# Keys first, the query weight in four blocks, three VectorE orders, and two heads' products in turns

**Profiler page.** The page is one execution under the profiler, slowest core; times in us unless marked ns, Lnnn a source line. Parts: engine busy times, 40 slices in busy tenths (PEclk is TensorE's granted clock), DMA queues, the critical chain, the costliest instruction groups (busy, mean ns, idle before and its releaser), DMA issues.

```text
span 569.4 us, 7788 instructions
## 1 busy us (share of the span) xinstructions
PE 540.6 (95%) x2922; PEld 432.5 (76%) x2922; DVE 361.5 (63%) x732; ACT 273.2 (48%) x507; POOL 153.5 (27%) x178
## 2 busy tenths in 40 slices
PE   5999999999799999999999989989999999999997
PEld 2665666867688877789889868779987877777785
DVE  4588379968879995555475379878766343454400
ACT  4975303368757345553363464534245544563200
POOL 5140200220738014211111115300022433596000
PEclk9999899999999999999999999999999999999999
DMA  8440142170060130600420020301005341110001
GB/s 349 193 148 1 45 177 105 44 295 2 0 251 38 32 126 1 249 1 2 157 94 1 1 92 1 139 2 52 1 1 184 135 151 57 57 46 1 2 37 38
DMA packets 7381, 47.09 MB, mean 83 GB/s; under 512 B 816, under 2 KB 1072, under 8 KB 4272
## 3 DMA queue, kind: packets, MB, share of 16 engines
q1 hardware_dynamic: 7344, 46.59, 21.7%
HBM read 45.54 MB, written 1.05 MB: 82 GB/s over the span
## 4 chain that ended last, share of the span: by engine, by line
PE 60%; DVE 27%; ACT 7%; issue 4%; DMA 1%; SPq 0%; POOL 0%; DVEq 0%; ACTq 0%
PE bank L470 12%; PE bank L472 10%; PE bank L471 10%; PE bank L559 3%; PE bank L684 2%; DVE STG L1900 2%; PE bank L809 2%; PE bank L1022 2%; PE bank L1021 2%; PE bank L1020 2%; PE bank L772 2%; PE bank L733 2%; DVE CONST L1583 2%; DMA STG<-in_wq 1%; PE bank L481 1%
## 5 line engine op out<-in xcount | busy, mean ns | idle before, releaser
L2023 POOL TENSOR_SCALAR PW<-PW,CONST 128x256 f32<-128x256 f32 x64 | 30.0, 482 | 119.5 <-DVE CONST L1800 109.5
L1962 POOL TENSOR_TENSOR RING<-STG,RING 128x512 fp32r<-128x512 f32 (+1 forms) x27 | 31.7, 1200 | 78.2 <-DVE NX L1477 39.8
L1900 DVE TENSOR_TENSOR STG<-STG,bank 128x512 f32<-128x512 f32 x33 | 22.5, 682 | 33.1 <-ACT STG L1387 33.0
L1424 DVE TENSOR_TENSOR PTW<-bank,PTW 128x512 fp32r<-128x512 f32 x32 | 22.1, 690 | 32.8 <-ACT PTW L1091 32.8
L470 PE MATMUL bank<-XT,RING 128*128 128x512 f32 (+1 forms) x104 | 38.3, 368 | 2.3 <-DVE STG L1900 1.4
L1319 ACT ACTIVATE PW<-bank,CONST 128x256 f32<-128x256 f32 x32 | 15.2, 475 | 51.4 <-DVE CONST L1787 51.4
L1991 POOL TENSOR_SCALAR STG<-STG,CONST 128x512 f32<-128x512 f32 x24 | 19.6, 839 | 75.1 <-DVE CONST L1591 75.1
L471 PE MATMUL bank<-XT,RING 128*128 128x512 f32 (+1 forms) x104 | 37.2, 357 | 0.0
L472 PE MATMUL bank<-XT,RING 128*128 128x512 f32 (+1 forms) x104 | 37.1, 357 | 0.0
L684 PE MATMUL bank<-FCT,XT 128*128 128x512 f32 x128 | 31.5, 397 | 0.7 <-ACT HB L1225 0.5
L712 PE MATMUL bank<-PJT,HT 128*128 128x512 f32 x128 | 30.4, 394 | 0.3 <-issue 0.3
(11 more groups left out here) (311 smaller groups left out, 1601.3 us busy)
## 6 DMA issues: line engine op xcount, KB each, us to landing
STG<-in_queries SPq DMA_DIRECT2D x4, 2176.0 KB, 8.4
STG<-in_mlp SPq DMA_DIRECT2D x11, 704.0 KB, 4.2
STG<-in_values SPq DMA_DIRECT2D x4, 1280.0 KB, 6.3
STG<-in_fc SPq DMA_DIRECT2D x4, 1024.0 KB, 5.9
STG<-in_pj SPq DMA_DIRECT2D x4, 1024.0 KB, 4.9
STG<-in_fold_qk SPq DMA_DIRECT2D x1, 2048.0 KB, 12.1
STG<-in_fold_vo SPq DMA_DIRECT2D x1, 2048.0 KB, 7.4
WDF<-in_wd SPq DMA_DIRECT2D x2, 1024.0 KB, 7.6
```

Source lines behind the costliest of these rows:

```text
L1424: dve.tensor_tensor(dst, psum(x)[:, :] if src is None else src, high.bitcast(F32), ALU.subtract).then_inc(*freed(x))
L1900: dve.tensor_tensor(hh[k % 2], sg[k % 2], bank[bank_of[x] + 1][:, :], ALU.mult).then_inc(*freed(x))
L1962: last = pool.tensor_tensor(dst[:, s], raw[:, s], high[:, s].bitcast(F32), ALU.subtract)
L2023: last = pool.tensor_scalar(pw[:, b % 4, i, :], pw[:, b % 4, i, :], mxs[:, u + 4 + i:u + 5 + i], 1.0, ALU.mult, ALU.mult)
```

**Starting point.**

| what | value |
|---|---|
| median of three runs | 569.18 us |
| profiled execution: its own time, its span | 571.33 us, 569.4 us |
| TensorE busy | 540.6 us (95%) |
| VectorE busy | 361.5 us (63%) |
| ScalarE busy | 273.2 us (48%) |
| GpSimd busy | 153.5 us (27%) |
| TensorE busy tenths, first four slices of 14.2 us | 5 9 9 9 |
| DMA in the first slice | 349 GB/s |
| granted clock of TensorE, mean | 0.997 |

**Reference program.**

```python
x = x + xattn0(layernorm(x), ctx)   # 16 heads of 32, causal; k, v = ctx @ Wkv.T
x = x + attn0(layernorm(x))         # one head of 512, causal within 64 tokens
x = x + ffn0(layernorm(x))          # ternary weights, 512 -> 2048 -> 512, gelu
x = x + xattn1(layernorm(x), ctx)   # 16 heads, latent keys and values of 128, rope
x = x + mixer1(layernorm(x))        # a causal convolution over 8 rows, silu
x = x + ffn1(layernorm(x))          # gated, 8 low-rank experts, the best 2 of them
```

**Change tried.** The load of the context's keys goes first, the identity and the four token tiles next, then the query weight as four blocks of 128 output features (256 KB each) with the values' weight between. VectorE casts block 0 and makes its low part ahead of the token tiles' low parts, and the other blocks behind them; GpSimd makes the low parts of blocks 2 and 3. TensorE makes three of the key products and the tiles first, and asks for each group's scores right after its query product. ScalarE's copies of keys and values are spread between the queries and the exponentials. VectorE's order changes in three other places: the last softmax division goes ahead of a fold; the hidden layer's first statistics go ahead of one tile and the up scales; in the last group of the fourth block two folds are done in their own step, and a residual sum goes behind the context's low part. Last, `queries_in_context` issues two heads' three products alternately instead of one head after the other.

```diff
@@ psum_plan
+    front = [(("K", g), g) for g in range(G0)] + [(("T0", t), 4 + t) for t in range(T)]
...
@@ sync
+            sp.dma_start(KVRAW[:, 0:1024], a["kv0"][:, 0:1024]).then_inc(kv0_in, 16)
+            sp.dma_start(ident, a["consts"][:, 0:128]).then_inc(ident_in, 16)
+            for t in range(T):
                 sp.dma_start(x3[:, t, :], a["x"].rearrange("(t p) d -> t p d", p=P)[t]).then_inc(x_in[t], 16)
-            sp.dma_start(STG[:, 0:2048], a["wq"]).then_inc(wq_in, 16)
+            sp.dma_start(STG[:, 0:512], a["wq"][0]).then_inc(wq_in[0], 16)
+            sp.dma_start(KVRAW[:, 1024:1536], a["kv0"][:, 1024:1536]).then_inc(wv0_in, 16)
+            for m in range(1, KC):
+                sp.dma_start(STG[:, 512 * m:512 * (m + 1)], a["wq"][m]).then_inc(wq_in[m], 16)
...
@@ tensor
             queries0(0)
+            context_values0(2)
+            pe.wait_ge(consts_in, 16)
+            scores0(0)
             queries0(1)
-            scores0(0)
-            keys0(2)
+            context_values0(3)
+            scores0(1)
             queries0(2)
-            scores0(1)
-            keys0(3)
+            probs0_transposed(0)
             queries0(3)
-            probs0_transposed(0)
...
+            tokens0(3)
             pe.wait_ge(pj_summed, 4)
             o = begin(("wp",))
...
-            def queries_in_context(g, h):
+            def queries_in_context(g, i):
...
+                for n, (s, m) in enumerate(((0, 0), (0, 1), (1, 0))):
+                    for h in (2 * i, 2 * i + 1):
+                        r = slice(R1 * (h % 2), R1 * (h % 2) + R1)
+                        last = pe.matmul(psum(("qp", g, h))[:, :], kr[r, s, 2 * g + i, :], qr[r, m, i, :],
+                                         start=(n == 0), stop=(n == 2))
...
@@ scalar
             queries_out0(0)
+            key_blocks(1)
             value_blocks(1)
+            queries_out0(1)
             value_blocks(2)
-            queries_out0(1)
+            exp0(0)
             value_blocks(3)
+            queries_out0(2)
+            probs_out0(0)
+            key_blocks(2)
+            queries_out0(3)
+            exp0(1)
+            key_blocks(3)
...
@@ vector
+            query_high(0)
+            query_low(0)
             for t in range(T):
                 low_tile("T0", t, xt_high, t + 1)
+            for m in range(1, KC):
+                query_high(m)
+            query_low(1)
...
             softmax0_shift(3)
+            softmax0_divide(3)
             fold_low("Wqk", 1)
-            softmax0_divide(3)
...
-            low_tile("T2", 2, xt_high, 2 * T + 3)
-            up_scaled(2, 4)
...
             hidden_means(0)
+            low_tile("T2", 2, xt_high, 2 * T + 3)
             hidden_clipped(0)
             low_tile("T2", 3, xt_high, 2 * T + 4)
+            up_scaled(2, 4)
...
+            own = [(G1 - 1, 2), (G1 - 1, 3)]
...
-                                if y[0] == "wo2":
+                                if y[0] == "wo2" and y[1:] not in own:
...
-                        if n == NB * G1:
-                            add_to_x(("y3", G1 - 1, 1), 1)
-                            x_stats(1)
...
-                    elif x[0] != "wo2":
+                    elif x[0] != "wo2" or x[1:] in own:
                         fold_low1(x)
+                if n == NB * G1:
+                    add_to_x(("y3", G1 - 1, 1), 1)
+                    x_stats(1)
```

More of the change, by code:

```diff
@@ L55, in psum_plan @@
 def psum_plan():
-    order = [("T0", 0), ("T0", 1), ("K", 0), ("K", 1), ("T0", 2), ("T0", 3)] + [("V", p) for p in range(4)]
     S = lambda g: [("S", g, 0), ("S", g, 1)]
@@ L60, in psum_plan @@
     O = lambda g: [("O", g, 0), ("O", g, 1)]
-    order += [("q", 0), ("q", 1)] + S(0) + [("K", 2), ("q", 2)] + S(1) + [("K", 3), ("q", 3)] + PT(0) + S(2) + O(0)
-    order += [("Wqk", 0)] + PT(1) + S(3) + O(1) + [("Wqk", 1)] + PT(2) + [("Wqk", 2)] + O(2) + PT(3) + [("Wqk", 3)] + O(3)
+    front = [(("K", g), g) for g in range(G0)] + [(("T0", t), 4 + t) for t in range(T)]
+    front += [(("V", 0), 4), (("V", 1), 5), (("q", 0), 6), (("V", 2), 7), (("S", 0, 0), 0), (("S", 0, 1), 4), (("q", 1), 1)]
+    front += [(("V", 3), 6), (("S", 1, 0), 5), (("S", 1, 1), 0), (("q", 2), 4), (("PT", 0, 0), 1), (("PT", 0, 1), 7), (("q", 3), 6)]
+    front += [(("S", 2, 0), 2), (("S", 2, 1), 5), (("O", 0, 0), 0), (("O", 0, 1), 4)]
+    order = []
+    order += [("Wqk", 0)] + PT(1) + S(3) + O(1) + [("PT", 2, 0), ("Wqk", 1), ("PT", 2, 1), ("Wqk", 2)] + O(2) + PT(3) + [("Wqk", 3)] + O(3)
     order += [("TO", t) for t in range(T)] + [("y0", t) for t in range(T)] + [("Wvo", 0), ("Wvo", 1)]
@@ L81, in take @@
         bank_of[x], turn_of[x] = b, turns[b]
+    for x, b in front:
+        take(x, b)
     for n, x in enumerate(order):
-        take(x, n % 8)
+        take(x, (1, 7, 6, 3, 2, 5, 0, 4)[n % 8])
     for x, b in mixer_order() + mlp_order():
@@ L249, in perceiver_blocks @@
         x_in = [sem(f"x_in{t}") for t in range(T)]
-        consts_in, kv0_in, wq_in, wout_in, ssm_in = sem("consts_in"), sem("kv0_in"), sem("wq_in"), sem("wout_in"), sem("ssm_in")
+        consts_in, kv0_in, wv0_in, wout_in, ssm_in = sem("consts_in"), sem("kv0_in"), sem("wv0_in"), sem("wout_in"), sem("ssm_in")
+        ident_in = sem("ident_in")
+        wq_in = [sem(f"wq_in{m}") for m in range(KC)]
         fold0_in = [sem("fold_qk_in"), sem("fold_vo_in")]
@@ L326, in perceiver_blocks @@
         rt = CONST[:, 1344:1536].rearrange("p (k t e) -> p k t e", k=6, t=T)
-        wq = WQO[:, 0:4096].rearrange("p (s c n) -> p s c n", s=2, c=KC)
+        wq = WQO[:, 0:4096].rearrange("p (s m c n) -> p s m c n", s=2, m=KC, c=KC)
         wout = WQO[:, 4096:8192].rearrange("p (s c n) -> p s c n", s=2, c=KC)
@@ L401, in _ @@
         def _(sp):
-            sp.dma_start(x3[:, 0, :], a["x"].rearrange("(t p) d -> t p d", p=P)[0]).then_inc(x_in[0], 16)
-            sp.dma_start(KVRAW[:, :], a["kv0"]).then_inc(kv0_in, 16)
-            for t in range(1, T):
+            sp.dma_start(KVRAW[:, 0:1024], a["kv0"][:, 0:1024]).then_inc(kv0_in, 16)
+            sp.dma_start(ident, a["consts"][:, 0:128]).then_inc(ident_in, 16)
+            for t in range(T):
                 sp.dma_start(x3[:, t, :], a["x"].rearrange("(t p) d -> t p d", p=P)[t]).then_inc(x_in[t], 16)
-            sp.dma_start(CONST[:, 0:465], a["consts"]).then_inc(consts_in, 16)
-            sp.dma_start(STG[:, 0:2048], a["wq"]).then_inc(wq_in, 16)
+            sp.dma_start(STG[:, 0:512], a["wq"][0]).then_inc(wq_in[0], 16)
+            sp.dma_start(KVRAW[:, 1024:1536], a["kv0"][:, 1024:1536]).then_inc(wv0_in, 16)
+            for m in range(1, KC):
+                sp.dma_start(STG[:, 512 * m:512 * (m + 1)], a["wq"][m]).then_inc(wq_in[m], 16)
+            sp.dma_start(CONST[:, 128:465], a["consts"][:, 128:465]).then_inc(consts_in, 16)
             sp.dma_start(CONST[:, 896:1152], a["ssm"]).then_inc(ssm_in, 16)
@@ L412, in _ @@
             sp.dma_start(ROPE[:, :], a["kv1"][:, 4096:4608]).then_inc(kv1_in, 16)
-            sp.wait_ge(wq_split_rest, 1)
-            sp.wait_ge(wq_split, 1)
+            sp.wait_ge(wq_split_rest, 2)
+            sp.wait_ge(wq_split, 2)
             sp.wait_ge(wout_split, 1)
@@ L494, in context_values0, with tokens @@
                                            start=True, stop=True))
+            def tokens(t):
+                pe.wait_ge(normed, t + 1)
+                to_features("T0", t, lambda j: n0[:, t, P * j:P * (j + 1)])
             keys0(0)
             keys0(1)
+            keys0(2)
+            pe.wait_ge(ident_in, 16)
+            tokens(0)
+            keys0(3)
+            for t in range(1, T):
+                tokens(t)
+            pe.wait_ge(wv0_in, 16)
             context_values0(0)
[L499 to L502, removed]
             context_values0(1)
[L504 to L507, removed]
             for t in range(T):
@@ L510, in queries0 @@
             def queries0(m):
+                if m < 2:
+                    pe.wait_ge(wq_split, m + 1)
+                else:
+                    pe.wait_ge(wq_split_rest, m - 1)
                 o = begin(("q", m))
                 for k in range(KC):
-                    last = three(o[:, :], [wq[:, s, k, P * m:P * (m + 1)] for s in (0, 1)],
+                    last = three(o[:, :], [wq[:, s, m, k, :] for s in (0, 1)],
                                  [xt[:, s, k, :] for s in (0, 1)], k == 0, k == KC - 1)
@@ L585, in _ @@
             fold_qk(2, 2, KC)
+            fold_qk(3, 0, 1)
             probs0_transposed(3)
-            fold_qk(3, 0, 2)
+            fold_qk(3, 1, 3)
             values0(3)
@@ L591, in _ @@
                 to_features("TO", t, lambda j: otok[:, t, P * j:P * (j + 1)])
-            fold_qk(3, 2, KC)
+            fold_qk(3, 3, KC)
             pe.wait_ge(wout_split, 1)
@@ L744, in _ @@
             filled(("wp",), pe.matmul(o[:, 0:4], ones, parts[:, 4:8], start=True, stop=True))
-            tokens0(3)
             up0(2)
@@ L782, in queries @@
```

(61 more changed lines are left out.)

**Forecast.** TensorE was taken to bound the kernel, busy 540.6 of 569.4 us. Start 5, other orders 2 and output weights' fold 1 summed to 8 us saved, so 561.2 us, with 557.5 to 566.0 as the range.

**Outcome.** Run time stayed within half a per cent, up by 0.27%.

The changed kernel took 571.19 us (median of 7 runs) where the kernel before took 569.43 us in the same sitting (7 runs): a ratio of 1.0027, with a 95% interval of 1.0014 to 1.0040. The change makes the kernel slower by about 0.3%. The profiled execution took 571.94 us, its span is 570.0 us, 0.6 us more than that of before; TensorE was busy for 540.7 us, as before, VectorE for 368.2 us instead of 361.5, and TensorE's mean granted clock was 0.991 instead of 0.997. The profiled execution of the kernel before took 571.33 us, 1.9 us above its median, and that of the changed kernel 0.75 us above its own, so a lead read from the two profiles is about 1.2 us larger than the medians give.

What follows compares the result with a forecast made beforehand.

Steps and rivals of the forecast that it cites:

- The start gains 5 us: Kernel's start: first query product 3.5 us earlier, softmax some 5 us; with last division ahead of a fold, together 5 us.
- The other orders of VectorE gain 2 us in the hidden layer: Hidden layer: statistics no longer behind up scales remove the 1.8 us HB wait, a tile fills half a microsecond: 2 us.
- Two heads in turns gain nothing: Two heads' six products: nothing expected, since they already start in pairs and end 0.97 us after the first.
- The last group's folds gain 1 us: Output weights WO: folding them in their own step saves about 1 of TensorE's 1.6 us wait.
- a wait to be moved and nothing gained: Context tile ahead of a residual sum: probably only moves a wait to the next layernorm.
- The strongest way to the other side: ScalarE's key and value copies between exponentials stall four softmax groups by 2 to 3 us each: about 571 us; slower 0.04.

**Why the prediction was wrong.**

The prediction was 561.2 us, faster by 8 us; the kernel took 571.19 us and is 0.3% slower. The main cause is one line of the four parts: the up scales of tiles 2 and 3, moved behind the low part of tile 3 in VectorE's queue, where they run beside GpSimd's rounding and stand ahead of the low parts for which the down product waits. With that line alone put back the kernel took 564.47 us, 6.7 us less than the change as made and 1% faster than before; with the hidden layer's reordering alone put into the kernel before, that one took 575.57 us, 5.9 us more. The point-by-point account:

- *The start gains 5 us.* The lead at the first up product is 4.9 us (125.98 before, 121.09 after), but about 2 us of that are luck of the profiled execution of the kernel before, most of it by the clock: TensorE waited 1.9 us for the last softmax at 56 to 58 us, and its granted clock then fell to 0.50. With only the hidden layer's order changed, the same opening waited 1.8 us there, kept a clock of 1.00 and reached that product at 123.74. Against this the new start gains 2.7 us (2.9 and 3.5 us in the two other kernels that have it), so the term was too large: the first query product gained 2.3 us and not 3.5, the first softmax 3.2 us and not some 5.
- *The other orders of VectorE gain 2 us in the hidden layer.* This is the step that failed. The wait for the clipped hidden tile did go, from 1.8 to 0.5 us, and the lead grew to 7.4 us. But the prediction counted only what the up scales had stood in front of, and took them as free where they went. They landed in front of the second tile's statistics and the first tile's low parts, which the down product needs, and inside GpSimd's rounding. TensorE waited 7.0 us and then ran 32 products in 10.1 us at half clock instead of 7.5. Expected: 2 us gained; measured, from the first up product to the end of these 32: from 4.9 us ahead to 1.95 us behind, 6.8 us lost.
- *How much is the order and how much GpSimd.* The chain of small steps took 2.7 us before and 6.8 us after, each two-column step 0.55 to 0.64 us while GpSimd rounded and 0.16 us when it had ended. Written with single columns, in the same place and beside the same rounding, the chain took 3.8 us and the kernel 568.14 us. So by the medians about 3 of the 6.7 us are the meeting with GpSimd, and 3.7 us the place in the queue with the half clock that still follows; the profiled spans (570.0 us as changed, 565.6 with single columns, 562.1 with the line put back) give 4.4 and 3.5 of 7.9 us.
- *Two heads in turns gain nothing.* Right: six products took 0.97 us before and 0.96 us after.
- *The last group's folds gain 1 us.* About right in size, not in its source: the lag of 1.95 us behind the down products, still 1.8 us at the two heads' products near 327 us, is 0.6 us at the end of the span. TensorE's waits for the output weights, out of which the 1 us was to come, fell only from 1.6 to 1.0 us; those for the contexts, where the prediction expected a wait to be moved and nothing gained, fell from 2.4 to 1.2 us.
- *The strongest way to the other side* was named as ScalarE stalling the softmax groups, with 571 us. The time came out near it by another way: VectorE did wait longer for ScalarE's exponentials, 5.0 us in all instead of 2.8, but TensorE's wait for the probabilities went from 1.9 to 0.3 us.

The Trainium skill, "SBUF — State Buffer", section "Who interferes with whom", says that a VectorE instruction with two SBUF inputs contends with a GpSimd instruction that reads SBUF, and that the later one blocks until the other has ended. The trace agrees: the steps with two full inputs (L1471 to L1473) begin 0.66 us apart beside GpSimd instructions that begin 0.67 us apart, and each ends with one of them, while the single-column steps with per-partition scalars are not held for that long. The two integer steps with one input (L1468, L1469) were held as well, 0.55 and 0.63 us; what that section says of two inputs does not cover them.

**What to carry to other kernels.**

Before a chain of small dependent steps is moved, read both sides of its new place: who stands behind it in that queue, and what GpSimd does in those microseconds; here nine steps of 0.16 to 0.17 us each took 0.55 to 0.64 us. A reordering that shortens the wait it aims at is not yet a gain, so follow the lead of one engine from event to event in both traces, and distrust an order that is only priced where the work leaves. Of four changes made together, undo the one whose lead turns over: here one line hid a gain of about 5 us. And before a term is priced or judged from a profile, compare the profiled execution with the median: one stretch of half clock in the kernel before made the new start look nearly 2 us better than it is.

**What the runs showed of the hardware that was not expected.**

Two-column steps on VectorE were lengthened by up to a factor of four next to GpSimd's rounding. Single-column steps without a second full input were not: the means of the clipping took 0.15 and 0.16 us at 142.3. The first step of the chain (L1504, which reads every second column) took 0.15 us too, but it began 0.02 us before one of GpSimd's instructions and may have passed between two; a step of its kind with four columns, at the changed kernel's start, was held for 1.24 us, until GpSimd's low parts of the query weight ended at 17.93:

```profile
14.83 3.10 POOL L2007 TENSOR_TENSOR WQO<-STG,WQO 128x512 fp32r<-128x512 f32 x2 [7.15 <-DVE WQO L1527]
...
15.00 1.79 DVE L1532 TENSOR_TENSOR WQO<-STG,WQO 128x512 fp32r<-128x512 f32 x1
...
16.71 1.24 DVE L1502 TENSOR_SCALAR CONST<-CONST 128x4 f32<-128x4 f32 x1
```

The low part of the second weight block took 1.79 us there, where that of the first, with GpSimd idle, took 0.69.

TensorE's clock fell to about half behind a wait of 1.9 us in the kernel before and behind one of 1.7 us in the kernel with the up scales put back. It did not fall behind the wait of 1.8 us at 150 to 152 us in the kernel before, nor, with only the hidden layer's order changed, behind a wait of 1.8 us in the very place of the first. The views by windows, of the kernel before

```profile
56.00:58.00 2.00, 0.20 (x1) 0.00 (x0) 1.93 (x4) 0.68 (x2) 0.00 (x0) 1.00 0.00 0
58.00:60.00 2.00, 1.87 (x9) 1.36 (x10) 1.08 (x3) 1.16 (x2) 1.05 (x4) 0.74 0.00 0
60.00:62.00 2.00, 2.00 (x4) 0.96 (x3) 0.00 (x0) 0.00 (x0) 1.60 (x6) 0.50 0.00 0
...
150.00:152.00 2.00, 0.19 (x2) 0.14 (x2) 2.00 (x2) 2.00 (x2) 2.00 (x3) 1.00 0.00 0
152.00:154.00 2.00, 2.00 (x18) 1.95 (x19) 2.00 (x4) 1.60 (x1) 2.00 (x4) 1.00 0.00 0
```

of the kernel before with the hidden layer's order alone changed

```profile
56.00:58.00 2.00, 0.43 (x4) 0.44 (x5) 1.97 (x4) 0.41 (x1) 0.00 (x0) 1.00 0.00 0
58.00:60.00 2.00, 2.00 (x11) 1.26 (x9) 0.52 (x1) 1.07 (x2) 1.54 (x5) 1.00 0.00 0
60.00:62.00 2.00, 2.00 (x17) 1.75 (x15) 0.00 (x0) 0.68 (x2) 1.61 (x6) 1.00 0.00 0
```

and of the kernel with the up scales put back

```profile
140.00:142.00 2.00, 2.00 (x7) 1.55 (x6) 1.24 (x1) 2.00 (x4) 2.00 (x4) 0.57 0.00 0
142.00:144.00 2.00, 2.00 (x7) 1.54 (x6) 1.93 (x4) 2.00 (x4) 2.00 (x4) 0.58 0.00 0
```

show it; why one wait costs the clock and an equal one does not stays open.
